# Decoder layers on eight cores: loads cut finer, one batch's second attention in halves, and new orders on every engine

## The diff under test

- LOADS: what was one load of a batch's x and its transposed ctx becomes two; `wk0` gets a load of its own; `decay` moves from the load of `x1` to that of `wq0`; `wq1` joins the load of the values `vp`; `wc1`, `wh` and `wo` join `wx`. The order of issue begins with `ctxt0`, `wk0`, `x0` where it began with `x0`, then `ctxt0` and `wk0` together. There are 20 loads of the same bytes in all.
- The second attention of batch 3 (`e`, the last work of the program) is done in halves of its heads: eight exponentials of half the size, two value products `e_va.3` and `e_vb.3`, two chains `_z0a` to `_z3a` and `_z0b` to `_z3b`, and the output product as `e_oa.3` and `e_ob.3`. The code of the halves stands in the kernel before too, where no schedule uses it.
- TensorE starts with four `idle` steps, not six; a fifth stands between `c_ub.3` and `d_h.1`.
- The orders of all engines and the PSUM banks are new. Some steps change engine, `c_z2.2` and `e_z2.1` from VectorE to GpSimd and `we_lo0.0` from GpSimd to VectorE among them.
- The branch `hold` of SyncE is added but appears in no schedule.

The diff, with most of the reordered strings left out:

```diff
 LOADS = {
-    "ctx0": [("ctxt0", KT * P), ("wk0", KT * D)],
+    "ctx0": [("ctxt0", KT * P)],
+    "wk0": [("wk0", KT * D)],
     "x0": [("x0", D), ("ident", P), ("eps", 2)],
     "v": [("wv0", KT * D)],
     "turn": [("turn_k", 2 * P), ("g", 4), ("bgate", E0), ("bq1", KT), ("bk1", 2 * KT), ("bx", E1 * BX), ("bh", 1), ("wl", E0), ("bl",
         E0), ("wgate", KT * E0), ("scales", 3), ("pick", GH)],
-    "q": [("wq0", KT * D), ("turn_q", 2 * P)],
-    "x1": [("x1", D), ("ctxt1", KT * P), ("decay", P)],
+    "q": [("wq0", KT * D), ("turn_q", 2 * P), ("decay", P)],
+    "x1": [("x1", D)],
+    "ctx1": [("ctxt1", KT * P)],
     "k1": [("wk1", KT * D)],
-    "x2": [("x2", D), ("ctxt2", KT * P)],
+    "x2": [("x2", D)],
+    "ctx2": [("ctxt2", KT * P)],
     "we0": [("we0", KT * 2 * D)],
     "we1": [("we1", KT * 2 * D)],
-    "x3": [("x3", D), ("ctxt3", KT * P)],
+    "x3": [("x3", D)],
+    "ctx3": [("ctxt3", KT * P)],
     "we2": [("we2", KT * 2 * D)],
     "we3": [("we3", KT * 2 * D)],
     "rows": [("be", D), ("bc1", D), ("bo", D)],
-    "q1": [("wq1", KT * D)],
-    "vp": [("vp0", H * BLK), ("vp1", H * BLK), ("vp2", H * BLK), ("vp3", H * BLK)],
-    "c1": [("wc1", KT * D), ("wh", KT * P), ("wo", KT * D)],
-    "mix": [("wx", E1 * 3 * KT * D)],
+    "vp": [("wq1", KT * D), ("vp0", H * BLK), ("vp1", H * BLK), ("vp2", H * BLK), ("vp3", H * BLK)],
+    "mix": [("wc1", KT * D), ("wh", KT * P), ("wo", KT * D), ("wx", E1 * 3 * KT * D)],
 }
...
     "pe": """
-        idle.0 idle.1 idle.2 idle.3 idle.4 idle.5 a_k.0 a_tr.0 a_k.1 a_k.2 a_tr.1 a_q.0 a_q.1 a_k.3 a_r.0 a_v.0 a_v.1 a_r.1 a_tr.2
-        a_tr.3 a_o.0 a_o.1 a_q.2 a_v.2 a_v.3 a_q.3 c_k.0 b_tr.0 b_tr.1 c_k.1 b_g.0 b_g.1 c_k.2 a_r.2 a_r.3 b_m1.0 a_o.2 a_o.3 b_w.0
-        b_w.1 b_m0.0 b_be.0 b_be.1 b_m2.0 b_m3.0 b_tr.2 b_tr.3 b_m0.1 b_g.2 b_g.3 b_m2.1 b_m1.1 b_m1.2 b_m3.1 c_tr.0 b_w.2 b_m0.2
-        c_q.0 b_w.3 b_be.2 b_m2.2 c_s.0 c_tr.1 b_be.3 b_m1.3 c_q.1 b_m3.2 c_s.1 c_mt.0 b_m0.3 c_ua.0 c_ub.0 b_m2.3 c_mt.1 b_m3.3
-        c_tr.2 c_v.0 c_q.2 c_ua.1 c_ub.1 c_o.0 c_s.2 c_tr.3 c_k.3 c_q.3 c_v.1 d_tr.0 c_mt.2 c_s.3 c_ua.2 c_ub.2 d_h.0 c_o.1 d_lg.0
-        c_v.2 c_mt.3 c_ua.3 c_ub.3 d_tr.1 c_o.2 d_h.1 d_q.0 c_v.3 d_lg.1 d_k.0 d_v.0 c_o.3 d_tr.2 e_s.0 d_h.2 d_k.1 d_lg.2 d_q.1
-        d_v.1 d_tr.3 e_s.1 e_mt.0 e_ua.0 e_ub.0 d_h.3 d_k.2 d_q.2 d_lg.3 e_v.0 e_mt.1 e_ua.1 e_ub.1 d_q.3 e_s.2 d_k.3 d_v.2 e_v.1
-        e_s.3 e_mt.2 e_ua.2 e_ub.2 e_ua.3 e_mt.3 d_v.3 e_ub.3 e_v.2 e_o.0 e_o.1 e_v.3 e_o.2 e_b.3 e_o.3
+        idle.0 idle.1 idle.2 idle.3 a_k.0 a_k.1 a_tr.0 a_k.2 a_tr.1 a_q.0 a_q.1 a_v.0 a_k.3 c_k.0 a_r.0 a_v.1 a_r.1 a_tr.2 a_o.0
+        a_o.1 c_k.1 a_tr.3 a_q.2 a_q.3 c_k.2 b_tr.0 b_tr.1 a_v.2 a_v.3 b_g.0 b_g.1 a_r.2 a_r.3 b_m0.0 b_m0.1 a_o.2 a_o.3 b_w.0
+        b_m2.0 b_be.0 b_m1.0 b_m3.0 b_w.1 b_tr.2 b_tr.3 b_m2.1 b_be.1 b_g.2 b_g.3 b_m1.1 b_m3.1 b_m2.2 b_m0.2 b_m1.2 b_w.2 b_w.3
...
+        e_mt.2 d_v.2 e_ua.2 e_ub.2 d_v.3 e_ua.3 e_mt.3 e_v.2 e_ub.3 e_o.0 e_o.1 e_va.3 e_vb.3 e_b.3 e_o.2 e_oa.3 e_ob.3
     """,
     "act": """
...
-        d_tr.3 e_mt.0 e_p0.0 e_p1.0 e_p2.0 e_p3.0 d_q.2 d_e.3 e_mt.1 d_k.2 e_p0.1 e_p1.1 e_p2.1 e_p3.1 d_q.3 d_k.3 d_v.2 e_mt.2
-        e_p0.2 e_p1.2 e_p2.2 e_mt.3 e_p3.2 e_yb.0 e_yb.1 d_v.3 e_p0.3 e_p1.3 e_p2.3 e_p3.3 e_yb.2
+        e_p0.2 e_p1.2 e_p2.2 e_p3.2 d_v.3 e_mt.3 e_yb.0 e_yb.1 e_p0a.3 e_p1a.3 e_p2a.3 e_p3a.3 e_p0b.3 e_p1b.3 e_p2b.3 e_p3b.3
+        e_yb.2
     """,
     "dve": """
...
-        e_m1.3 e_m2.3 e_m3.3 d_c2.3 e_mh.3 e_ml.3 e_z1.1 e_z3.0 e_z2.1 e_z3.1 e_z0.2 e_z1.2 e_z3.2 e_o.0 e_o.1 e_z0.3 e_z1.3 e_z2.3
-        e_z3.3 e_o.2 e_o.3
+        e_m0.3 e_m1.3 d_c2.3 e_m2.3 e_m3.3 e_z3.0 e_mh.3 e_z1.1 e_ml.3 e_z3.1 e_z0.2 e_z1.2 e_o.0 e_z3.2 e_o.1 e_z0a.3 e_z1a.3
+        e_z0b.3 e_z2a.3 e_z1b.3 e_z2b.3 e_z3a.3 e_z3b.3 e_o.2 e_o.3
     "pool": """
-        a_ve.0 a_rs.0 a_ve.1 a_rs.1 a_ka.0 a_ka.1 fill.0 a_ve.2 a_ve.3 a_rs.2 a_rs.3 a_nm.3 we_lo0.0 a_ka.3 b_ve.0 b_ve.1 b_rs.0
-        b_rs.1 a_qa.3 b_ve.2 b_ve.3 b_rs.2 b_rs.3 select.0 c_ve.0 c_rs.0 c_ve.1 c_rs.1 c_nm.1 c_ve.2 c_rs.2 c_nm.2 c_xb.0
-        c_ve.3 c_rs.3 c_nm.3 c_xb.1 d_xb.0 d_ve.0 d_rs.0 c_xb.2 c_xb.3 d_ve.1 d_rs.1 d_nm.1 d_ve.2 d_rs.2 d_nm.2 d_ve.3 d_rs.3
-        d_nm.3 d_xb.1 e_z2.0 e_z2.2 d_xb.2 d_xb.3
+        a_ve.0 a_rs.0 fill.0 a_ve.1 a_rs.1 a_ve.2 a_ka.1 a_ve.3 a_rs.2 a_rs.3 a_nm.3 select.0 a_ka.2 b_ve.0 b_ve.1 b_rs.0 b_rs.1
+        a_qa.2 b_lo.0 b_ve.2 b_ve.3 b_rs.2 b_rs.3 b_nm.2 c_ve.0 b_lo.3 c_rs.0 c_nm.0 c_ve.1 c_rs.1 c_ve.2 c_xb.0 c_rs.2 c_ve.3
+        c_xb.1 c_rs.3 d_ve.0 d_rs.0 c_xb.2 c_xb.3 d_ve.1 d_rs.1 d_nm.1 c_z2.2 d_ve.2 d_rs.2 d_nm.2 d_ve.3 d_rs.3 d_nm.3 e_z2.0
+        e_z2.1 d_xb.0 d_xb.1 e_z2.2 d_xb.2 d_xb.3
     """,
     "sp": """
-        in_x0.0 in_ctx0.0 in_x1.0 in_turn.0 in_x2.0 in_q.0 in_x3.0 in_v.0 in_we0.0 in_we1.0 in_q1.0 in_we2.0 in_k1.0 in_vp.0
-        in_we3.0 in_rows.0 in_mix.0 in_c1.0 e_out.0 e_out.1 e_out.2 e_out.3
+        in_ctx0.0 in_wk0.0 in_x0.0 in_ctx1.0 in_x1.0 in_turn.0 in_ctx2.0 in_q.0 in_x2.0 in_x3.0 in_v.0 in_ctx3.0 in_k1.0 in_we0.0
+        in_we3.0 in_rows.0 in_we2.0 in_we1.0 in_mix.0 in_vp.0 e_out.0 e_out.1 e_out.2 e_out.3
     """,
 }
 
 
 
 BANK = {
-    "idle": "7 7 7 7 7 7", "a_k": "0 2 3 7", "a_tr": "1 4 5 6", "a_q": "5 6 1 5", "a_r": "1 4 5 0", "a_v": "0 2 4 2",
+    "idle": "7 7 7 7 3", "a_k": "0 1 3 0", "a_tr": "2 4 7 4", "a_q": "5 6 5 7", "a_v": "7 4 0 2", "c_k": "2 3 6 7", "a_r": "1 5 1 7",
...
-    "e_u": "6245 3570 3705 4612", "e_v": "2 0 0 7", "e_o": "3 5 4 0",
+    "e_u": "7360 7136 7306 1427", "e_v": "0 3 0 -", "e_va": "- - - 3", "e_vb": "- - - 0", "e_o": "6 5 6 1",
 }
...
                 if s == "e_out":
                     sp.wait_ge(sem["e_o.free"], t + 1)
                     sp.dma_start(out[t], e_out[t % TWO][:, :]).then_inc(sem[f"stored_{t % TWO}"], 16)
+                elif s == "hold":
+                    sp.wait_ge(sem["b_w.full"], t + 1)
                 else:
                     load(s[3:])
 
```

More of the change, by code:

```diff
@@ new lines @@
+        a_o.1 c_k.1 a_tr.3 a_q.2 a_q.3 c_k.2 b_tr.0 b_tr.1 a_v.2 a_v.3 b_g.0 b_g.1 a_r.2 a_r.3 b_m0.0 b_m0.1 a_o.2 a_o.3 b_w.0
+        b_m2.0 b_be.0 b_m1.0 b_m3.0 b_w.1 b_tr.2 b_tr.3 b_m2.1 b_be.1 b_g.2 b_g.3 b_m1.1 b_m3.1 b_m2.2 b_m0.2 b_m1.2 b_w.2 b_w.3
+        c_tr.0 c_tr.1 b_be.2 b_be.3 c_q.0 c_q.1 c_s.0 b_m3.2 b_m0.3 c_s.1 b_m2.3 c_mt.0 b_m1.3 c_ua.0 c_ub.0 c_tr.2 b_m3.3 c_mt.1
+        c_q.2 c_v.0 c_ua.1 c_ub.1 c_s.2 c_k.3 c_tr.3 c_o.0 c_v.1 c_q.3 c_mt.2 c_ua.2 c_ub.2 c_s.3 d_tr.0 c_o.1 d_h.0 c_v.2 d_lg.0
@@ L75 @@
+        c_ua.3 c_mt.3 d_tr.1 c_ub.3 idle.4 d_h.1 c_o.2 c_v.3 d_lg.1 d_k.0 d_q.0 d_v.0 d_tr.2 c_o.3 d_h.2 d_k.1 d_lg.2 e_s.0 d_q.1
+        d_v.1 d_tr.3 e_s.1 d_h.3 e_mt.0 e_ua.0 e_ub.0 d_lg.3 d_k.2 d_q.2 e_ua.1 e_mt.1 e_v.0 e_ub.1 d_k.3 e_s.2 d_q.3 e_v.1 e_s.3
+        e_mt.2 d_v.2 e_ua.2 e_ub.2 d_v.3 e_ua.3 e_mt.3 e_v.2 e_ub.3 e_o.0 e_o.1 e_va.3 e_vb.3 e_b.3 e_o.2 e_oa.3 e_ob.3
     """,
     "act": """
-        a_tr.0 a_tr.1 a_v.0 we_hi0.0 a_v.1 a_tr.2 gates.0 we_hi1.0 a_tr.3 a_v.2 a_v.3 b_tr.0 b_tr.1 b_hi.0 we_hi2.0 c_k.0 b_e.0
@@ L78 @@
-        b_e.1 b_hi.1 we_hi3.0 b_w.0 b_w.1 c_k.1 b_tr.2 b_tr.3 b_hi.2 b_e.2 b_e.3 b_w.2 c_tr.0 b_hi.3 c_k.2 c_q.0 b_w.3 c_tr.1 c_q.1
-        c_mt.0 c_p0.0 c_p1.0 c_p2.0 c_p3.0 c_mt.1 c_tr.2 c_q.2 c_p0.1 c_p1.1 c_p2.1 c_p3.1 c_tr.3 c_k.3 c_q.3 c_mt.2 d_tr.0 c_p0.2
-        c_p1.2 c_p2.2 c_p3.2 d_e.0 c_mt.3 c_p0.3 d_tr.1 c_p1.3 c_p2.3 c_p3.3 d_q.0 d_e.1 d_k.0 d_tr.2 d_k.1 d_q.1 d_v.0 d_v.1 d_e.2
-        d_tr.3 e_mt.0 e_p0.0 e_p1.0 e_p2.0 e_p3.0 d_q.2 d_e.3 e_mt.1 d_k.2 e_p0.1 e_p1.1 e_p2.1 e_p3.1 d_q.3 d_k.3 d_v.2 e_mt.2
@@ L82 @@
-        e_p0.2 e_p1.2 e_p2.2 e_mt.3 e_p3.2 e_yb.0 e_yb.1 d_v.3 e_p0.3 e_p1.3 e_p2.3 e_p3.3 e_yb.2
+        a_tr.0 a_tr.1 a_v.0 we_hi0.0 a_v.1 gates.0 a_tr.2 a_tr.3 c_k.0 c_k.1 b_tr.0 b_tr.1 b_hi.0 b_hi.1 we_hi1.0 we_hi2.0 we_hi3.0
+        c_k.2 b_e.0 b_e.1 a_v.2 a_v.3 b_w.0 b_w.1 b_tr.2 b_tr.3 b_hi.2 b_hi.3 b_e.2 b_e.3 b_w.2 b_w.3 c_tr.0 c_tr.1 c_q.0 c_q.1
+        c_mt.0 c_p0.0 c_p1.0 c_tr.2 c_p2.0 c_p3.0 c_q.2 c_mt.1 c_p0.1 c_p1.1 c_p2.1 c_p3.1 c_k.3 c_tr.3 c_mt.2 c_q.3 c_p0.2 c_p1.2
+        d_tr.0 c_p2.2 c_p3.2 c_mt.3 d_e.0 d_tr.1 c_p0.3 c_p1.3 c_p2.3 c_p3.3 d_e.1 d_q.0 d_tr.2 d_k.0 d_k.1 d_v.0 d_q.1 d_tr.3 d_v.1
@@ L83 @@
+        d_e.2 e_mt.0 e_p0.0 e_p1.0 e_p2.0 e_p3.0 d_e.3 d_q.2 e_mt.1 d_k.2 e_p0.1 e_p1.1 e_p2.1 e_p3.1 d_k.3 d_q.3 e_mt.2 d_v.2
+        e_p0.2 e_p1.2 e_p2.2 e_p3.2 d_v.3 e_mt.3 e_yb.0 e_yb.1 e_p0a.3 e_p1a.3 e_p2a.3 e_p3a.3 e_p0b.3 e_p1b.3 e_p2b.3 e_p3b.3
+        e_yb.2
     """,
     "dve": """
-        warm.0 a_st.0 a_ag.0 a_nm.0 a_st.1 a_ag.1 a_k.0 a_st.2 a_nm.1 a_ag.2 a_k.1 a_st.3 a_q.0 a_ag.3 a_qa.0 a_q.1 a_nm.2 a_qa.1
-        a_k.2 a_ka.2 a_r.0 a_r.1 a_k.3 a_o.0 a_o.1 b_st.0 b_st.1 a_q.2 b_ag.0 b_ag.1 we_lo1.0 b_nm.0 a_qa.2 b_nm.1 a_q.3 b_lo.0
@@ L87 @@
[L87 to L98, removed]
@@ L99 @@
-        d_w0.3 e_z0.0 d_w1.3 d_c2.2 d_c1.3 d_w2.3 d_b0.3 d_b1.3 e_z1.0 e_m0.2 e_m1.2 e_m2.2 e_m3.2 e_z0.1 e_mh.2 e_ml.2 e_m0.3
```

(21 more changed lines are left out.)

## The program it belongs to

```python
x = x + tanh(g_xattn[0]) * retention(layernorm(x), ctx, ctx)             # stage a: Wq, Wk, Wv, xpos, decay mask, no softmax
x = x + tanh(g_ffn[0])   * experts(layernorm(x))                         # stage b: 8 experts, top 2 by a softmax gate, biases
x = x + tanh(g_xattn[1]) * attention(k=ctx, q=layernorm(x), v=ctx)       # stage c: 16 heads of 16, softmax, Wc
x = x + tanh(g_ffn[1])   * mixed_attention(layernorm(x))                 # stages d and e, below

def mixed_attention(h):
    logits = relu(h.mean(axis=1) @ Wg1 + bg1) @ Wg2 + bg2                # 4 experts, top 2 for the whole entry
    w = softmax of the top two, zero elsewhere
    q, k, v = (h @ sum(w[e] * W[e]) + sum(w[e] * b[e]) for W in (Wq, Wk, Wv))   # stage d
    return softmax(q @ k.T / 4) @ v, in 16 heads of 16, @ Wo + bo        # stage e
```

## Where the time went without the edit

| | |
|---|---|
| median time (3 runs) | 127.64 us (127.57 to 127.81) |
| the profiled execution's own time | 128.5 us |
| span of the slowest core in it | 126.7 us (all cores 125.5 to 126.7) |
| busy: PE, DVE, ACT, POOL | 116.5, 99.4, 56.1, 38.7 us |
| chain that ended last | PE 65%, DVE 14%, issue 8%, DMA 7% |
| loads | 18, 10.67 MB in all |
| mean granted TensorE clock, cores 0 to 3, cores 4 to 7 | 0.977, 0.993 |

### Its profile

The page is one execution under the profiler, slowest core; times in us unless marked ns, Lnnn a source line. Parts: engine busy times, 40 slices in busy tenths (PEclk is TensorE's granted clock), DMA queues, the critical chain, the costliest instruction groups (busy, mean ns, idle before and its releaser), DMA issues.

```text
span 126.7 us, 3590 instructions; the slowest of 8 cores (125.5 to 126.7 us)
## 1 busy us (share of the span) xinstructions
PE 116.5 (92%) x1264; PEld 97.2 (77%) x1264; DVE 99.4 (78%) x321; ACT 56.1 (44%) x152; POOL 38.7 (31%) x77
## 2 busy tenths in 40 slices
PE   6977999999999989999999998899996999979891
PEld 6866998998888768776878877687785988667660
DVE  0345999579989996989895999798897979994671
ACT  4011092375520136110717646364575688539800
POOL 0226789500192016000718601706080001000240
PEclk9999988888999999999999999999999999999999
DMA  3999999999810000000000000000000000000022
GB/s 82 202 278 294 302 321 319 359 349 357 287 59 5 0 3 5 0 0 0 5 5 0 0 5 0 5 3 0 0 5 0 0 5 10 0 0 5 0 83 83
DMA packets 3185, 10.89 MB, mean 86 GB/s; under 512 B 352, under 2 KB 1120, under 8 KB 2912
## 3 DMA queue, kind: packets, MB, share of 16 engines
q1 hardware_dynamic: 3168, 10.67, 27.1%
HBM read 10.14 MB, written 0.52 MB: 84 GB/s over the span
## 4 chain that ended last, share of the span: by engine, by line
PE 65%; DVE 14%; issue 8%; DMA 7%; SPq 2%; DVEq 1%; POOL 1%; ACT 0%
PE bank L950 40%; PE bank L983 7%; DMA held<-data 7%; PE bank L993 6%; PE bank L1010 6%; DVE held L760 3%; PE bank L955 3%; PE bank L1000 2%; SPq L319 2%; PE bank L1123 1%; DVE held L606 1%; DVE b_wt L738 1%; DVE e_ty L788 1%; DVEq L301 1%; DVE e_smx L767 1%
## 5 line engine op out<-in xcount | busy, mean ns | idle before, releaser
L452 ACT ACTIVATE held<-bank 128x512 f32<-128x512 f32 x32 | 16.7, 607 | 11.0 <-PE bank L1000 10.8
L760 DVE SCALAR_TENSOR_TENSOR held<-bank,b_wt,held 128x256 f32<-128x256 f32 x32 | 15.3, 480 | 1.5 <-PE bank L950 0.2
L950 PE MATMUL bank<-held 128*128 128x128 f32 (+1 forms) x80 | 13.5, 315 | 1.5 <-DMA held<-data 1.5
L950 PEld LDWEIGHTS bank<-held 128*128 128x128 f32 x80 | 11.5, 204 | 2.2 <-DMA held<-data 1.8
L950 PE MATMUL bank<-we_h,b_th 128*128 128x512 f32 x32 | 11.6, 445 | 0.0
L950 PE MATMUL bank<-we_h,b_tl 128*128 128x512 f32 x32 | 10.2, 398 | 0.0
L767 DVE TENSOR_REDUCE c_smx<-bank 128x4 f32<-128x512 f32 x16 | 10.1, 680 | 0.1
L950 PE MATMUL bank<-we_l,b_th 128*128 128x512 f32 x32 | 10.1, 397 | 0.0
L767 DVE TENSOR_REDUCE e_smx<-bank 128x4 f32<-128x512 f32 x16 | 10.0, 679 | 0.1
L942 DVE SCALAR_TENSOR_TENSOR d_wx<-held,d_e 128x512 f32 x12 | 8.7, 741 | 1.8 <-issue 0.9
L950 PE MATMUL bank<-d_t,d_wx 128*128 128x128 f32 x64 | 8.9, 284 | 0.0
(11 more groups left out here) (168 smaller groups left out, 273.6 us busy)
## 6 DMA issues: line engine op xcount, KB each, us to landing
held<-data SPq DMA_DIRECT2D x1, 3072.0 KB, 26.2
held<-data SPq DMA_DIRECT2D x4, 512.0 KB, 11.7
held<-data SPq DMA_DIRECT2D x5, 256.0 KB, 9.1
held<-data SPq DMA_DIRECT2D x3, 384.0 KB, 8.7
held<-data SPq DMA_DIRECT2D x1, 1024.0 KB, 16.0
held<-data SPq DMA_DIRECT2D x1, 640.0 KB, 27.1
out<-e_out SPq DMA_DIRECT2D x4, 128.0 KB, 1.7
held<-data SPq DMA_DIRECT2D x1, 320.0 KB, 6.0
```

The source lines that it names most:

```text
L452: nc.scalar.activation(pt[s][g][:, :, :], tiles(psum(f"{s}_u{g}", t)), ACT.Exp).then_inc(sem[f"{s}_u.free"], 1)
L760: nc.vector.scalar_tensor_tensor(stream[t], psum(s[:4], t)[:, i * D:(i + 1) * D], b_wt[now][:, e:e + 1], stream[t], ALU.mult, ALU.add).the ...
L950: return nc.tensor.matmul(dst, lhs, rhs, start=k == 0, stop=k == last)
```

## Forecast, written ahead of the run

It took operand loads to bound the start, TensorE the middle, and batch 3's serial chain the end: 127.64 - 0.4 (start) - 0.7 (end) - 0.3 (middle) = 126.2 us, between 125.0 and 127.6.

## Measured

The changed kernel took 130.7 us, median of four executions (129.43 to 131.62), against 127.70 us before (127.57 to 127.81). The medians stand 3.0 us apart, a ratio of 1.024.

A forecast was written before the change was run, and what follows sets the result against it.

The forecast's parts named there:

- TensorE's work stays the same; the new orders can only remove waits: Middle, where TensorE carries the chain: only small waits could go, 0.3 us less, the least certain term.
- the strongest way to the other side: Middle: new orders and banks open waits of a microsecond or two, giving 128.4 us; chance of slower 0.15.
- The start: Loads up to the first query projection: first key projection near 5 us, query projection 0.4 us earlier.
- the bytes ahead of the query projection: Start: 1.62 MB ahead of it against 1.75 MB, at an estimated 0.3 MB per us, 0.4 us less.
- The end: Batch 3's last exponentials, value product, division and output product, done in halves: net 0.7 us less.
- The eight half exponentials: End, ScalarE: about 0.37 us each, 3.0 us where four took 2.07, so 0.9 us more.
- What follows them: End: value and output products save 0.55 us each; VectorE's steps fall from 2.12 to about 1.6 us.

## Afterwards

### Why the prediction was wrong

The forecast was 126.2 us, 1.4 us less than 127.64; measured were 130.7 us, 3.0 more than 127.70.

**The main cause: in every execution of the changed kernel TensorE's granted clock fell from 1.00 to 0.50 on four or five of the eight cores, for some three to seven microseconds each, and the slowest core sets the time.** In the traced execution the four cores that kept their clock took 125.9 to 126.4 us and the four that fell 126.6 to 128.0. They fell between 7 and 15 us, where TensorE stood without work for 0.9 to 1.7 us between its first and its second key projection and, on three of the four, for 0.5 to 1.05 us more close behind. A second place shows once the start is filled: small waits of TensorE between 94 and 98 us, behind which one or two cores fell in four of the five traces taken so.

Both places were then filled with matmuls of zeros that wait for nothing. With two more steps of them at the start and two between 94 and 98 us the kernel took 128.00 us in seven executions (127.82 to 128.58), without a single fall, 0.64 us above the kernel before on the same chip. With the start filled alone it took 130.63 us on one chip and 129.64 on another, with a fall in 11 of 14 executions; with the later place filled alone 129.97 us, with a fall in four of four. These three are 3.4, 2.2 and 2.5 us above the kernel before beside them. So of the loss of 3.0 us about 2.4 are clock, 3.0 less 0.64; by the ratios, 1.015 and 1.0062, it is 1.1 of 1.9 us. The numbers come from different chips, each set against the kernel before on its own. The zeros, 0.6 to 0.7 us a step in the trace, stand in waits that were there anyway: cores at full clock took 125.3 to 125.9 us with both places filled. How much the later place costs the changed kernel as it stands is not shown, as its one trace has no fall there.

By the Trainium skill, page "TensorE: Matmul & The Clock Gate", section "What's actually happening", "the default state is throttled, and activity releases the throttle"; its section "A second HAM failure mode: psum-queue depth-cycling" tells of a kernel in which small idle times between groups of matmuls make the clock go up and down. The traces agree with both in that 0.50 came behind TensorE's waits, and that no core had a mean clock below 0.997 in the seven executions with zeros in them.

**The step that failed first: "TensorE's work stays the same; the new orders can only remove waits", put at 0.3 us less.** Both halves are wrong. The work stays the same in columns, but not in time once the clock falls: with the start filled, one core had 64 matmul records between 98 and 104 us where another had 132. The forecast had no term for what idle time does to the clock. And the new orders added waits: between 18 and 65 us TensorE waited 2.9 us where, in the old order at full clock, it waited 0.8. The longest are released by VectorE, with the gate's weights of the experts (two waits of 1.4 us in all). At full clock the middle, from the first query projection to the last exponentials, took 105.9 to 106.1 us in the new orders with both places filled, and 104.5 to 104.8 us in the old order with four steps of zeros at the start: 1.4 us more, not 0.3 less. The forecast named waits of a microsecond or two as the strongest way to the other side, at 128.4 us, and that is close to what the change costs without its clock (128.0); it gave a slower kernel a chance of only 0.15.

**The start, forecast at 0.4 us less: no gain came.** The first key projection came at 4.4 to 5.1 us, not at 5.3 to 7.2, but the bytes ahead of the query projection were not what held it. x0 now lands behind ctxt0 and wk0: VectorE takes its first statistics at 6.64 us where it did at 3.48, and TensorE waits 0.5 to 1.5 us for the normalised x on seven of the eight cores. The query projection starts without any wait for a load, but at 11.15 to 11.71 us on the cores at full clock, against 10.15 to 11.77 before. Starting one product early helps only if its successors can follow.

**The end, forecast at 0.7 us less: right in the sum, by luck.** It measured 0.64 us less, because two misses of 0.7 us cancelled. The eight half exponentials took 2.32 us, not 3.0, as they follow each other every 0.29 us, less than the 0.47 us of a lone copy of their size; they cost 0.25 us where 0.9 was forecast. What follows them became 0.9 us shorter, not 1.6: in the halves of the output product TensorE itself was the limit, as its last twelve records ran back to back from 122.5 to 125.3 us.

**What stays open.** At full clock the change still costs 0.64 us (128.00 against 127.36 us; 0.8 us by the ratio of 1.0062). That agrees with 1.4 us more in the middle and 0.6 less at the end. That the 1.4 us are the waits for VectorE in stage b is argued, not shown: computing the gate's weights earlier only exchanged waits of 0.8 and 0.4 us for one of 1.5. Nor is it shown what makes one core fall and not another. The waits have a part in it, as filling them ended the falls, but they do not decide alone. In the changed kernel one core waited 1.40 and 1.00 us at the start and kept its clock, and another fell behind 0.92 and 1.05. With the start filled, a single wait there of up to 1.6 us for the normalised x stayed, and no traced core fell behind it. Near 97 us, two cores of one such execution had the same waits at the same times, busy 3.00 of 4 us each, and only one fell. The kernel before was busy 2.99 to 3.33 of the 4 us from 94 to 98 us, and did not fall there. To that extent the theory that the falls come by chance holds too, and which core falls changes from execution to execution.
